# A state-space block on one core: B rows by DMA, turns ahead of a half's first product, and convolution and first softplus on VectorE

## The edit

It does these things at once. The convolution's taps 7 and 8, and their sum, go from GpSimd to VectorE, which adds them to its own accumulation. The x projection makes two directions in one result (direction k and k + 2, 64 rows apart), with 24 products instead of 48 (TensorE instructions of the trace count two for each). B's rows are stored to HBM with C's and spread over the partitions by DMA into `brep`; ScalarE copies a spread row to the PSUM bank that VectorE reads; the selection products on TensorE and the split of the rows into bf16 parts on ScalarE and VectorE go away. The first half's softplus has its last steps on VectorE instead of GpSimd. In the scan stage TensorE issues the turns of the turned state ahead of the first product of a half, which waits for y's evacuation; the turned state has three slots for exp instead of two; the running softplus has two buffers for u_e and u_r; the y = D*x products are one in each of a half's first three bodies instead of three in the last; y is stored after exp 7 instead of 8.

```diff
-FREE_T, SLOTS_T = DT, 2
+FREE_T, SLOTS_T = DT, 3
+FREE_U = 2
-TAPS_V = 7
-CONV_V = TAPS_V + 1
+CONV_V = 9
+KP = K // 2
...
# SyncE
-                        sp.dma_start(c_rows[k], xd[C_ROW:C_ROW + N, k, :]).then_inc(c_stored, 16)
+                        sp.dma_start(rows_bc[k], x_rows(k, B_ROW, 2 * N)).then_inc(bc_stored, 16)
...
+                                if m < PLAIN:
+                                    sp.wait_ge(b_ready, gb * PLAIN + m + 1)
+                                    sp.sem_inc(space_seen, 1)
+                                    sp.dma_start(brep[:, m, :], row(i * BODY + m)).then_inc(b_copied[m], 16)
                                 sp.wait_ge(hc_done, gb * BODY + m + 1)
                                 sp.sem_inc(space_seen, 1)
+                                sp.dma_start(crep[:, m, :], row(N + i * BODY + m)).then_inc(c_copied[m], 16)
...
# TensorE
-                        for k in range(K):
+                        for q in range(KP):
                             for j in range(NH):
-                                mm = pe.matmul(ps[:, k * NH + j, :], xproj[:, k, t, :], walk(xc[:, t, :], k % 2 == 1, j),
+                                mm = pe.matmul(ps[:, q * NH + j, :], xproj[:, q, t, :], walk(xc[:, t, :], q == 1, j),
                                                start=t == 0, stop=t == DT - 1)
...
                             turn(CB, kh + 1, i - 1)
-                        row_b(kh, i * BODY + 1, gb * PLAIN + 1)
                         if follows:
                             accumulate(gb - 1, 2)
-                        row_b(kh, i * BODY + 2, gb * PLAIN + 2)
-                        if follows:
                             accumulate(gb - 1, 3, stop=first)
-                        if last:
-                            _, j, by_columns, _ = stage(kh)
-                            pe.wait_ge(y_ready, it * DT + DT)
-                            pe.wait_ge(y_evac, ONE + it * (KH * DT) + kh * DT)
-                            for d in range(DT):
-                                pe.matmul(ps[:, Y0 + d, :], ident, walk(y[:, d, :], by_columns, j), start=False, stop=False)
-                        if first:
-                            pe.wait_ge(y_evac, ONE + it * (KH * DT) + kh * DT)
-                            if kh == 0:
-                                pe.wait_ge(turn_ready, it * BODIES_L + BODIES)
-                        accumulate(gb, 0, start=first)
-                        if not last:
-                            row_b(kh, (i + 1) * BODY, gb * PLAIN + 3)
-                        elif kh + 1 < KH:
-                            row_b(kh + 1, 0, gb * PLAIN + 3)
-                        turn_scaled(gb, 0)
                         on_kh, on_i = (kh + 2, 0) if last else (kh + 1, i + 1)
                         if on_kh < KH:
                             pe.wait_ge(turn_ready, it * BODIES_L + BODIES + kh * BODIES + i)
                             unit(on_kh, on_i)
-                        turn_scaled(gb, 1)
-                        turn_scaled(gb, 2)
+                        if first:
+                            for d in range(DT):
+                                turn_scaled(gb, d)
+                            pe.wait_ge(y_evac, ONE + it * (KH * DT) + kh * DT)
+                            accumulate(gb, 0, start=True)
+                        else:
+                            accumulate(gb, 0)
+                            for d in range(DT):
+                                turn_scaled(gb, d)
                         accumulate(gb, 1)
+                        if not last:
+                            _, j, by_columns, _ = stage(kh)
+                            pe.wait_ge(y_ready, it * DT + DT)
+                            pe.matmul(ps[:, Y0 + i, :], ident, walk(y[:, i, :], by_columns, j), start=False, stop=False)
...
# ScalarE
-                    def copy_rows(k):
-                        for j in range(NH):
-                            act.wait_ge(xd_summed, it * (K * NH) + k * NH + j + 1)
-                            cols = slice(j * HALF, (j + 1) * HALF)
-                            nc.scalar.activation(xd[:, k, cols], ps[:, k * NH + j, :], ACT.Identity, bias=one_row)
-                            nc.scalar.activation(parts[:, k, cols], ps[:, k * NH + j, :], ACT.Identity, bias=one_row)\
-                                .then_inc(hi_ready, 1)
+                    def keep_rows(q, j):
+                        act.wait_ge(xd_summed, it * (KP * NH) + q * NH + j + 1)
+                        nc.scalar.activation(xd[:, q, j * HALF:(j + 1) * HALF], ps[:, q * NH + j, :], ACT.Identity, bias=one_row)\
+                            .then_inc(rows_ready, 1)
...
+                    def copy_b(m, gb, body):
+                        act.wait_ge(b_copied[m], 16 * (body + 1))
+                        act.wait_ge(mult_done, gb * PLAIN + m + 1)
+                        nc.scalar.activation(ps[:, BB, :], brep[:, m, :], ACT.Copy).then_inc(b_ready, 1)
...
-                                act.wait_ge(scan_done, FREE_A + gs - (SLOTS_T - 1) if turned_s >= SLOTS_T else gs - FREE_A + 1)
+                                act.wait_ge(scan_done, gs - FREE_A + 1)
...
+                            if s in (2, 5):
+                                copy_b(s // DT + 1, gb, gb)
+                            elif s == 8 and not (last and kh + 1 == KH):
+                                copy_b(0, gb + 1, gb + 1)
...
-                            if s == 8 and first and kh > 0:
+                            if s == 7 and first and kh > 0:
                                 store_y(kh - 1)
...
-                        with act.Fori(1, BODIES - 1) as i:
-                            scan_body(kh, i, False, False)
-                        scan_body(kh, BODIES - 1, False, True)
+                        for i in range(1, BODIES):
+                            scan_body(kh, i, False, i == BODIES - 1)
...
# VectorE
-                        for t in range(TAPS_V):
+                        for t in range(CONV_V):
...
-                        dve.wait_ge(conv_pool, it * (CONV_P * DT) + CONV_P * (d + 1))
-                        dve.tensor_tensor(y[:, d, :], y[:, d, :], conv_sum[:, d, :], ALU.add).then_inc(conv_tap, 1)
...
-                    split_rows(0)
-                    split_rows(1)
                     for d in range(DT):
                         dve.wait_ge(v_w1, it * DT + d + 1)
                         dve.scalar_tensor_tensor(out=v_w[:, d, :], in0=v_w[:, d, :], scalar=-1.0, in1=v_e[:, d, :],
                                                  op0=ALU.add, op1=ALU.subtract).then_inc(v_step, 1)
-                        if d + 2 < K:
-                            split_rows(d + 2)
+                        dve.wait_ge(v_step, it * DT + d + 1)
+                        dve.tensor_tensor(v_r[:, d, :], v_r[:, d, :], v_w[:, d, :], ALU.subtract).then_inc(v_sum, 1)
+                        dve.wait_ge(v_sum, it * DT + d + 1)
+                        dve.wait_ge(v_ln, it * DT + d + 1)
+                        dve.tensor_tensor(delta(0)[:, d, :], v_r[:, d, :], v_l[:, d, :], ALU.add).then_inc(v_delta, 1)
+                        dve.wait_ge(v_delta, it * DT + d + 1)
+                        dve.tensor_tensor(du(0)[:, d, :], delta(0)[:, d, :], xc[:, d, 0:HALF], ALU.mult).then_inc(v_du, 1)
...
# GpSimd: the convolution's taps and the first softplus are gone; its scan loop holds two bodies for the two buffers
-                        with pool.Fori(0, BODIES) as i:
+                        with pool.Fori(0, BODIES // 2) as pair:
+                            for parity in range(2):
+                                i = pair * 2 + parity
```

## What the kernel has to compute

```python
xv, z = split(layer_norm(x) @ in_w)                  # 384 channels each
xc = silu(depthwise_conv3x3(xv) + conv_b)
xs = stack([rows, columns, rows reversed, columns reversed])     # K = 4 directions, L = 1024 positions
dts, Bs, Cs = einsum(xs, xproj_w)                    # 12 + 16 + 16 rows for each direction
delta = softplus(einsum(dts, dt_w) + dt_b)           # 384 x 1024 for each direction
h = exp(delta_t * A) * h + (delta_t * x_t) * B_t     # for N = 16 states, over L
ys = sum_n h * C_t + Ds * x
y = layer_norm(sum of the directions put back in order) * silu(z)
x = x + y @ out_w
x = x + gelu(layer_norm(x) @ w1) @ w2
```

## The kernel as it stood

| | before |
|---|---|
| median of 3 runs | 31,573.47 us (31,547.05 to 31,612.56) |
| profiled execution | 31,544.86 us, span 31,543.0 us |
| PE busy | 24,396.3 us (77%), 66,744 instructions |
| PE weight loads busy | 10,981.2 us (35%) |
| DVE busy | 25,555.5 us (81%) |
| ACT busy | 17,334.0 us (55%) |
| POOL busy | 21,708.8 us (69%) |
| DMA | 1,394.18 MB, mean 44 GB/s |
| granted PE clock | 0.906 mean |
| chain that ended last | issue 37%; DVE 23%; POOL 17%; PE 16%; ACT 4% |
| scans on DVE (L859), six forms | two commonest: 6,270.2 and 5,956.5 us busy, 1,265 and 1,204 ns each |
| times B on DVE (L839) | 5,973.7 us busy, 1,728 ns each |
| times C on POOL (L1057) | 15,874.8 us busy, 3,448 ns each |
| exp on ACT to PSUM (L661) | 7,101.8 us busy, 686 ns each |

### Its profile

How to read it: one execution, slowest core, us unless ns; L and a number is a source line. 1 busy time by engine, 2 the same in 40 slices (tenths; PEclk the granted TensorE clock), 3 DMA queues, 4 the chain that set the end, 5 groups by cost and what they waited for, 6 DMA issues and landing times.

```text
span 31543.0 us, 342901 instructions
## 1 busy us (share of the span) xinstructions
PE 24396.3 (77%) x66744; PEld 10981.2 (35%) x67608; DVE 25555.5 (81%) x20448; ACT 17334.0 (55%) x29528; POOL 21708.8 (69%) x11596
## 2 busy tenths in 40 slices
PE   7777777777777777777777777777777777777777
PEld 3333333333333333333333333333333333333333
DVE  8888888887888788888788878887878887888887
ACT  5555555555555555555555555555555555555555
POOL 7766666666766666666676666666667666666666
PEclk8999999999899999999989999999998999999999
DMA  1111111111111111111111111111111111111111
GB/s 52 43 44 44 44 44 44 44 44 41 51 44 44 44 43 44 44 44 44 41 51 44 44 44 44 44 44 44 44 40 52 44 44 44 44 44 44 44 44 41
DMA packets 686810, 1394.18 MB, mean 44 GB/s; under 512 B 77984, under 2 KB 78112, under 8 KB 675488
## 3 DMA queue, kind: packets, MB, share of 16 engines
q1 hardware_dynamic: 685472, 1377.64, 14.0%
HBM read 1364.74 MB, written 12.58 MB: 44 GB/s over the span
## 4 chain that ended last, share of the span: by engine, by line
issue 37%; DVE 23%; POOL 17%; PE 16%; ACT 4%; DVEq 1%; POOLq 1%; ACTq 0%; another core or an unknown queue 0%
DVE hb L839 12%; DVE hb L859 11%; PE ps L380 10%; POOL hb L1057 9%; PE ps L407 2%; POOL work L1000 2%; POOL u_w L991 2%; POOL hb L1024 2%; PE ps L355 2%; ACT y L617 1%; PE ps L373 1%; ACT a_side L661 1%; ACT ps L661 1%; POOL hb L1035 1%; POOL work L1040 1%
## 5 line engine op out<-in xcount | busy, mean ns | idle before, releaser
L1057 POOL TENSOR_TENSOR hb<-hb,crep 128x1536 f32<-128x1536 f32 x4608 | 15874.8, 3448 | 2573.4 <-DVE hb L859 2371.3
L380 PE MATMUL ps<-hb,cst 128*128 128x512 f32 x27648 | 14439.1, 664 | 3381.9 <-POOL hb L1057 1800.2
L661 ACT ACTIVATE ps<-work,a_neg 128x512 f32<-128x512 f32 x10368 | 7101.8, 686 | 4611.1 <-DVE hb L859 4611.1
L380 PEld LDWEIGHTS ps<-hb,cst 128*128 128x128 f32 x27648 | 5506.2, 209 | 9611.5 <-issue 7023.8
L859 DVE TENSOR_TENSOR_SCAN hb<-ps,carry,hb 128x512 f32<-128x512 f32 x5184 | 6270.2, 1265 | 86.4 <-DVE hb L839 21.9
L839 DVE TENSOR_TENSOR hb<-work,ps 128x1536 f32<-128x1536 f32 x3456 | 5973.7, 1728 | 156.2 <-POOL work L1040 156.2
L859 DVE TENSOR_TENSOR_SCAN hb<-ps,hb 128x512 f32<-128x512 f32 x5184 | 5956.5, 1204 | 94.6 <-ACT ps L661 76.0
L1024 POOL TENSOR_TENSOR hb<-xvp,win 128x1024 f32<-128x1024 f32 x216 | 562.0, 2621 | 3879.9 <-ACT xvp L542 3879.9
L859 DVE TENSOR_TENSOR_SCAN hb<-a_side,ps 128x512 f32<-128x512 f32 x1728 | 2063.5, 1213 | 1266.2 <-PE ps L373 1016.4
L859 DVE TENSOR_TENSOR_SCAN hb<-a_side,carry,ps 128x512 f32<-128x512 f32 x1728 | 2129.7, 1266 | 1106.3 <-PE ps L373 963.4
L661 ACT ACTIVATE a_side<-work,a_neg 128x512 f32<-128x512 f32 x3456 | 2345.4, 711 | 822.9 <-DVE hb L859 802.6
(11 more groups left out here) (128 smaller groups left out, 22964.7 us busy)
## 6 DMA issues: line engine op xcount, KB each, us to landing
crep<-c_rows SPq DMA_DIRECT2D x4608, 256.0 KB, 3.1
wout<-w_out SPq DMA_DIRECT2D x36, 1641.0 KB, 7.0
wscan<-w_scan SPq DMA_DIRECT2D x36, 1638.0 KB, 6.7
win<-w_in SPq DMA_DIRECT2D x36, 785.0 KB, 4.6
c_rows<-xd SPq DMA_DIRECT2D x144, 64.0 KB, 1.9
x<-x_in SPq DMA_DIRECT2D x4, 768.0 KB, 5.7
out<-x SPq DMA_DIRECT2D x4, 768.0 KB, 4.3
wscan<-w_tail SPq DMA_DIRECT2D x4, 756.5 KB, 4.0
```

The costliest lines, as they stand in the source:

```text
L380: mm = pe.matmul(ps[:, Y0 + d, :], ident, hb[:, m, d, :], start=start, stop=stop)
L661: nc.scalar.activation(to, delta(kh)[:, s % DT, :], ACT.Exp, scale=a_neg[:, bass.ds(k * N * DT + i * STEPS + s, 1)]).then_inc(exp_done, 1)
L1057: pool.tensor_tensor(hb[:, nn, :, :], hb[:, nn, :, :], spread_c(crep, nn), ALU.mult)\
```

## On the chip

The kernel now needs 7.9% less time.

The changed kernel takes 29,070.56 us (29,068.74 to 29,074.06) against 31,561.26 us: ratio 0.9208, 95% interval 0.9192 to 0.9224. Some 2,490 us are gone, 69 us in each of the 36 layers. The forecast was 29,000 us, between 28,700 and 29,600.

A forecast was written before the change was run, and what follows sets the result against it. VectorE was taken to set the pace; 11 + 17 + 45 = 73 us a layer, times 36, is 2,630 us saved, rounded down for GpSimd-bound bodies to forecast 29,000 us, 8 in 10 between 28,700 and 29,600.

The forecast's parts named there:

- The convolution's term: Convolution ahead of the scans: nine taps on VectorE, three times, cost 34 to 35 us instead of 45.2; 11 us a layer saved.
- The stretch between convolution and scans: Last Silu to first product with B: 36.7 us falls to some 18 to 20 us, saving 16 to 18 us a layer.
- the scans' term: Scans: most of VectorE's 30.8 + 35.0 us idle a layer ahead of scans reading turned products goes; 45 us saved.
- three slots for exps: Turned scans: three slots, with turns ahead of y's evacuation, remove most of VectorE's idle time; no separate size given.
- the DMAs and ScalarE's copies lie aside: Each scan body: three added 256 KB transfers and three ScalarE copies of some 0.7 us lie aside, ScalarE being busy 55%.
- GpSimd would keep some of the waits: Ahead of turned scans: GpSimd, nearly as full as VectorE per body, keeps some of the 30.8 + 35.0 us idle.
- The strongest way to end slower: A B row's landing, 3.1 us, exposed in each of 1,152 bodies adds 3,570 us: about 32,500 us; chance of slower 0.03.

## Review

### Why the prediction was right

The forecast was 29,000 us from three savings a layer: 11 us in the convolution, 16 to 18 us between convolution and scans, 45 us in the scans, 73 in all (2,630 us, rounded down). Measured a layer: 11.4, 14.7 and 44.3 us, less 1.8 us given back after the scans: 68.6 us, and 36 x 68.6 = 2,470 us of the 2,491 us that the kernel gained (31,561.26 to 29,070.56 us, ratio 0.9208, interval 0.9192 to 0.9224).

**The main cause is the start of a half.** Before, TensorE waited for ScalarE to store y, then made the first product over the states (5.48 us), and only then the turns that VectorE's next scan reads; VectorE stood 5.19 us. Half of the product's 5.48 us was TensorE's clock: after 4.84 us of idling for the store it ran at a granted clock of 0.51, and six such instructions take 2.74 us at 1.00 a little later. With the turns issued first, and y stored after exp 7 instead of 8, VectorE stands 0 us there, and 1.91 us at the next body, where the product ends late. With both edits undone in the changed kernel it took 30,276.1 us: 1,206 us more, 48% of the whole gain. With the order alone undone it took 29,681.6 us (611 us more); with the order alone done in the kernel before, 30,947.6 us (590 us less). So the order is worth about 600 us in either kernel, whichever way B's rows come.

That the two figures are so near is partly luck, for they are net of different sums: in the kernel before, VectorE's waits for turns fall by 1,450 us, its waits for exps rise by 354 and 461 us of waits for the late product come in; in the changed kernel the waits for turns are 1,133 us less, those ahead of the products with B 487 us more, and those for exps play no part. The earlier store is worth another 594 us while the product stands first. In the changed kernel the store thereby passes one exp, that exp's wait for VectorE, and the copy of a B row, and starts 2.37 us earlier; the copy (0.58 us) did not stand there in the kernel before, so a part of the 1,206 us takes back what the change itself would have added. What the store is worth with the turns ahead was not run.

**The convolution's term was right, with its mechanism.** The sum took 1.3 us a tap from the stretch where GpSimd was quiet, against 17.88 us for six beside GpSimd's multiplications. In the changed kernel, where GpSimd is idle during the convolution, a tile's last eight taps took 10.53 us, 1.3 us each, and the convolution 33.7 us instead of 45.1. With the last two taps put back on GpSimd the convolution was 45.1 us again and the kernel 315 us slower; that is less than 36 x 11.4 = 410 us, because the two stretches behind ran 2.6 us a layer shorter, the first of them at a granted TensorE clock of 0.65 instead of 0.58 in the layer looked at. The Trainium skill, page "SBUF — State Buffer", section "SBUF: two separate sides", says that VectorE and GpSimd share one pair of ports under an exclusive lock, which a VectorE operation with two inputs in SBUF needs while GpSimd reads SBUF. The traces agree: the taps, with both inputs in SBUF, took 3.0 us beside GpSimd and 1.3 us alone, while the product with B, which has one input in PSUM, takes 1.73 us in the mean with GpSimd busy in 558 of 634 us of the scan stage, and 1.76 us as a layer's first, when GpSimd is still idle.

**The stretch between convolution and scans was mis-sized by 2 to 3 us.** The prediction reckoned 18 to 20 us for what stays; it is 22.0 us. It gave the products no price of their own; the rows point to them. The x projection's last eight TensorE instructions took 7.20 us (0.90 us each) and the six of the first softplus 3.29 us, at a mean granted clock of 0.58 of full speed, so for the most part at the lower of the two levels (1.2 GHz), after TensorE had waited 5.81 us for the last Silu. At 0.46 us each, as six of the same size take in 2.74 us at full clock in the scans, the eight would have taken 3.7 us by estimate, 3.5 us less, and the next products stand behind them. In the stretch of before the mean clock was 0.72, over twice the products. That halving them lowered the clock is not shown: no run had the halved projection alone, and with the last taps back on GpSimd the clock was 0.65 with just as few. Of the 14.7 us saved, 6.0 us are the bf16 copies and splits of B's rows (the kernel before with B's rows by DMA alone needs 30.8 us here instead of 36.8); the halved projection and the softplus on VectorE share the rest and were not separated.

**Three steps of the scans' term were wrong in part, though its size was right.** First, the prediction named three slots for exps as a cause. With two slots the changed kernel takes 29,069.9 us: they are worth nothing. VectorE's 364 us of waits for those exps in the kernel before (128.8 + 235.2 us) are under 5 us with three slots and with two. In the trace of before, ScalarE stood at the running softplus's absolute value, an instruction between the turned exps, 2,309.5 us for GpSimd's sum and 1,539.5 us for TensorE's products of that softplus; the change gives it a second buffer and moves those products ahead of the turns, and both waits are gone. The buffer is the likelier cause: when the kernel before was run with the turns ahead, the wait for TensorE's products there fell to 338.4 us, but that for GpSimd's sum rose to 2,664.8 us and VectorE's waits for these exps to 718.3 us. No run had the buffer alone.

Second, the prediction held that the DMAs and ScalarE's copies lie aside. Alone in the kernel before they do not: with B's rows by DMA alone that kernel took 31,650.3 us, 0.37% slower (interval 0.23% to 0.51%), 9.4 us a layer more in the scans for the 6.0 us less ahead of them. One of ScalarE's copies stands ahead of y's store there, and VectorE's wait at a half's start grows from 5.29 to 5.94 us in the mean, 4.6 us a layer. TensorE's granted clock over the scans is 0.88 instead of 0.91; whether that is a cause of the rest, or follows from longer waits, is open, for in the changed kernel, also without the selection products, it is 0.92. Whether the changed kernel would be faster with the selection products was not run.

Third, the prediction took 45 us of 65.8 because GpSimd would keep some of the waits ahead of the turned scans. It did not: those waits fell by 61 us a layer, from 65.9 to 4.5. But a wait that the prediction did not name came in, ahead of the products with B, 19.8 us a layer where it was 4.3: 13.1 of them for TensorE's product over the states, which the new order makes late, and 5.6 for GpSimd. That the net came so near to 45 us is luck.

**What stays open.** Of the scans' 44.3 us a layer the two edits of the half's start make 33.5. The other 10.8 us are left to the second softplus buffers, the running softplus's products moved ahead, the products y = D*x spread over three bodies, TensorE's turns no longer behind the selection products, and ScalarE's unrolled bodies, net of the price of ScalarE's copies; no run tells these apart. In the kernel before, 37 of the 65.9 us a layer of waits ahead of the turned scans lay at the seven half starts that follow another half; the other 29, in the first half and in the bodies between, went too but for 4.5 us in all.

The strongest way to end slower, one landing of a B row exposed in each body, did not come: the rows land in 3.2 us, but ScalarE's copies wait only 54.5 us in all for a landing, and VectorE 29.4 us in all for the copies.

### What to carry to other kernels

Where an in-order engine serves two consumers, look at what stands in its stream behind a wait for a buffer to come free: here moving three short turns ahead of one product was worth about 600 us of 31,500 in two kernels that differ in much else, and freeing the buffer 2.4 us earlier, by storing it ahead of an instruction that waited for VectorE and of a copy, as much again while the product stood first. Ask also what the wait does to the clock: the product behind it took 5.48 us instead of 2.74. Read a new buffer's or slot's worth from what its consumer's producer waits for, not from the consumer's wait: the wait for exps was put down to a slot and was gone with two slots as well. Price what is left of TensorE's work behind a wait at the lower clock: here each product cost up to twice as much (0.90 us instead of 0.46).

### What the runs showed of the hardware

Putting work back on GpSimd made a later stretch faster: with the longer convolution the granted clock in the next 20.75 us was 0.65 instead of 0.58 (one layer each), and the stretch 1.2 us shorter in the mean of all layers. And 64% more bytes by DMA (2,283.89 MB after, 1,394.18 MB before) left the landing of a 256 KB broadcast of a C row at 3.1 us.
